# Value groups as two passes of 128 rows with a shared leftover, and a new slot order for ScalarE and VectorE

**Trace summary.** One profiled execution on the slowest core, in us unless ns is written; L12 is line 12 of the kernel. 1 busy time (PEld: TensorE's weight loads), 2 busy tenths in 40 slices (PEclk: granted clock), 3 DMA queues, 4 the chain that ended last, 5 costly groups with the idle time before them and its releaser, 6 DMA issues.

```text
span 287.9 us, 6741 instructions
## 1 busy us (share of the span) xinstructions
PE 264.8 (92%) x2143; PEld 214.1 (74%) x2145; DVE 216.4 (75%) x716; ACT 169.4 (59%) x397; POOL 126.3 (44%) x162
## 2 busy tenths in 40 slices
PE   8999999969999999999999999999786789999950
PEld 3799987667877977877787787787464369999940
DVE  3448996882978988888798898886894637889870
ACT  2884648673765865765676586576232247766630
POOL 4013735020336434443542633542623204989884
PEclk9999999997999999999999999999988699999995
DMA  3999999942114305314322231320330021222110
GB/s 107 350 397 420 378 386 386 286 107 69 38 54 119 88 24 127 88 30 106 89 58 77 74 101 34 86 73 12 83 75 9 19 56 42 68 59 69 41 36 8
DMA packets 17330, 34.02 MB, mean 118 GB/s; under 512 B 3037, under 2 KB 9663, under 8 KB 16976
## 3 DMA queue, kind: packets, MB, share of 16 engines
q1 hardware_dynamic: 15904, 31.19, 35.5%
q0 software_dynamic: 1248, 2.14, 2.3%
q10 hardware_dynamic: 144, 0.26, 0.3%
HBM read 11.61 MB, written 11.71 MB: 81 GB/s over the span
## 4 chain that ended last, share of the span: by engine, by line
PE 52%; SPq 20%; POOL 11%; issue 6%; DVE 5%; DMA 3%; ACT 1%; POOLq 1%; DVEq 0%; ACTq 0%
SPq L384 10%; PE b L764 10%; PE b L733 8%; POOL out L558 6%; PE b L684 5%; PE b L696 5%; POOL kp_all L567 5%; PE b L744 5%; PE b L697 5%; PE b L685 4%; PE b L686 4%; PE b L705 2%; SPq L422 2%; SPq L410 1%; SPq L408 1%
## 5 line engine op out<-in xcount | busy, mean ns | idle before, releaser
L937 ACT ACTIVATE kp_all<-b 128x512 f32<-128x512 f32 x64 | 33.5, 602 | 13.7 <-PE b L705 13.1
L1019 ACT ACTIVATE kp_all<-b,kp_all 128x128 f32<-128x128 f32 x92 | 26.3, 370 | 13.0 <-PE b L849 13.0
L522 POOL COPY z_all<-z_all 64x1024 f32<-64x1024 f32 x14 | 21.6, 1545 | 26.7 <-ACT z_all L947 26.2
L522 POOL COPY z_all<-x_in 64x1024 f32<-64x1024 f32 x16 | 18.8, 1174 | 30.5 <-ACT x_in L947 28.4
L764 PE MATMUL b<-z_all,pt_sb 128*64 128x128 f32 x512 | 31.5, 276 | 0.0
L947 ACT ACTIVATE x_in<-b 128x512 f32<-128x512 f32 x32 | 19.0, 594 | 19.7 <-PE b L686 18.5
L733 PE MATMUL b<-kp_all,x1t_all 128*64 128x512 f32 x128 | 30.3, 594 | 0.0
L764 PEld LDWEIGHTS b<-z_all,pt_sb 128*64 128x64 f32 x512 | 27.7, 137 | 2.3 <-issue 0.4
L696 PE MATMUL b<-ctxt_hi,a_hi 128*128 128x256 f32 x104 | 29.2, 311 | 0.0
L684 PE MATMUL b<-b_hi,ctxt_hi 96*128 96x512 f32 x64 | 28.3, 442 | 0.0
L697 PE MATMUL b<-ctxt_again,a_lo 128*128 128x256 f32 x104 | 27.1, 291 | 0.0
(11 more groups left out here) (148 smaller groups left out, 639.4 us busy)
## 6 DMA issues: line engine op xcount, KB each, us to landing
routed_rows<-pad_row SPq DMA_DIRECT2D x9, 990.0 KB, 22.3
z_all<-x_in SPq DMA_DIRECT2D x16, 256.0 KB, 3.5
z_all<-z_all SPq DMA_DIRECT2D x14, 256.0 KB, 3.7
ew_all<-in_experts SPq DMA_DIRECT2D x1, 2576.0 KB, 15.6
w_all<-in_w SPq DMA_DIRECT2D x1, 2048.0 KB, 20.1
kp_all<-routed_rows SPq DMA_DIRECT2D x23, 66.0 KB, 1.8
x_in<-in_x SPq DMA_DIRECT2D x2, 512.0 KB, 6.9
ctxt_left<-ctxt_lo SPq DMA_DIRECT2D x28, 32.0 KB, 1.9
```

Source lines behind the costliest of these rows:

```text
L522: g.tensor_copy(z_all[rows, p % 3, b, :, :], z_in[p % 2][rows, b, :, :]).then_inc(z_stay_ok, 1)
```

**Timings so far.**

| what | value |
|---|---|
| median of 3 runs | 291.18 us (289.3 to 291.83) |
| the profiled execution, its own time | 289.62 us |
| its span | 287.9 us |
| its mean granted TensorE clock | 0.962 |
| busy, share of the span | PE 92%, PEld 74%, DVE 75%, ACT 59%, POOL 44% |
| PE idle before the first transposes of probabilities (L744) | 2.2 us, ended by DMA split<-a_hi |

**Reference program.**

```python
x = layernorm(x + gelu_l2(x @ key_params.T) @ value_params)

q, k, v = heads(x @ Wq), heads(ctx @ Wk), heads(ctx @ Wv)      # per sequence: 64 queries, 64 keys
x = layernorm(x + merge(softmax(q @ k.T / 8) @ v) @ Wo + bo)

logits = x @ Wr + br
e, gate = argmax(logits), max(softmax(logits))
x = layernorm(x + gate * (gelu(x @ W1[e] + b1[e]) @ W2[e] + b2[e]))
```

**Change tried.** Value groups of the slots 0 to 12 are made as the key groups are: b is spread over 128 rows by six further transfers, each group has two passes of 128 rows, and the last 32 rows of four groups stand side by side. The expert weights are loaded in four parts inside the slots, no more in the opening, and the spread of a is issued ahead of that of the context. The router takes its logits from the residual before its norm (its weights are centred once, and the scale is applied to the logits), so its transpose waits for the residual alone; GpSimd applies the norm and copies the token's number. ScalarE copies all four value groups of the slot before at the start of a slot; VectorE makes the scores' softmax_begin before the moments. The last tiles are put in another order, and some small VectorE operations of the choice fall away.

```diff
+            def values_most(k):
+                o, q, j, g = bank_of(number[k]), k[1] // 2 % 2, k[1] % 2, k[2]
+                o = o.rearrange("p (a c d) -> p a c d", a=2, c=2)
+                pe.wait_ge(kz_ok, was_of(number[k]) + 1)
+                mm(o, ctxt_hi[:, q, P * j:P * (j + 1)], b_hi[:, :, 2 * g:2 * g + 2, :], start=True, stop=False)
+                mm(o, ctxt_again[:, q, P * j:P * (j + 1)], b_lo[:, :, 2 * g:2 * g + 2, :], start=False, stop=False)
+
+            def values_left(four):
+                q, j = four[0][1] // 2 % 2, four[0][1] % 2
+                for r, k in enumerate(four):
+                    rows = slice(THIRD * r, THIRD * (r + 1))
+                    o = bank_of(number[k]).rearrange("p (a c d) -> p a c d", a=2, c=2)
+                    mm(o, ctxt_left[rows, q, P * j:P * (j + 1)], b_left[rows, :, :, :], start=False, stop=True
+                       ).then_inc(kz_ps, 1)
...
 # SyncE
-            sp.dma_start(ew_all[:, :, :], experts).then_inc(experts_in_ok, 16)
-            sp.dma_start(w2_all[:, :, :, :], w2).then_inc(experts_in_ok, 16)
...
-            ctx_spread(1)
             sp.wait_ge(a_hi_ok, 4)
...
+            ctx_spread(1)
+            sp.wait_ge(b_lo_ok, 4)
+            sp.dma_start(b_hi[C:P, :, :, :].bitcast(F32), b_hi[0:THIRD, :, :, :].bitcast(F32)).then_inc(b_more_ok, 16)
...
+                if p % 2 == 1 and p < E:
+                    sp.dma_start(ew_all[:, p - 1:p + 1, :], experts[:, p - 1:p + 1, :]).then_inc(experts_in_ok, 16)
+                    sp.dma_start(w2_all[:, p - 1:p + 1, :, :], w2[:, p - 1:p + 1, :, :]).then_inc(experts_in_ok, 16)
...
 # GpSimd
+            def norm2(p):
+                pl.wait_ge(rs2_ok, p + 1)
+                wait(pl, scat_ok[p % 3], 16 * (p // 3))
+                g.tensor_scalar(row[:, p % 3, 0:D], r2[:, p % 2, :], mv2[:, p % 2, 0:1], rs2[:, p % 2:p % 2 + 1],
+                                ALU.subtract, ALU.mult).then_inc(x2_ok, 1)
+                g.tensor_copy(row[:, p % 3, TOKEN:TOKEN + 1].bitcast(I32), token_no[:, p:p + 1]).then_inc(number_ok, 1)
...
 # TensorE
             def x2_transpose(p):
-                pe.wait_ge(x2_ok, p + 1)
-                nc.tensor.transpose(bank[7][:, 0:P], row[:, p % 3, 0:D], ident[:, :]).then_inc(x2t_ps, 1)
+                pe.wait_ge(r2_ok, p + 1)
+                wait(pe, x2t_ok, p)
+                nc.tensor.transpose(x2t_bank_of(p), r2[:, p % 2, :], ident[:, :]).then_inc(x2t_ps, 1)
...
             def slot(p):
...
-                for n, g in enumerate(values_of(p)):
-                    if n == 2:
+                for n, k in enumerate(values_of(p)):
+                    if n == 2 and p < NT - 3:
                         x2_transpose(p)
-                    group(number[g])
+                    if p < NT - 3:
+                        values_most(k)
+                    else:
+                        group(number[k])
+                if p < NT - 3:
+                    values_left(values_of(p))
...
 # ScalarE
             def slot(p):
-                if p == NT - 3:
-                    prob_copy(p)
+                if p >= 1:
+                    for g in values_of(p - 1):
+                        group_copy(number[g])
+                prob_copy(p)
                 exps(p + 1)
-                if p >= 1:
-                    group_copy(number[values_of(p - 1)[3]])
-                if p != NT - 3:
-                    prob_copy(p)
                 for g in keys_of(p):
                     group_copy(number[g])
                 if p >= 1:
                     gate_exp(p - 1)
-                for n, g in enumerate(values_of(p)[:3]):
-                    if n == 2:
-                        x2t_copy(p)
-                    group_copy(number[g])
+                if p < NT - 3:
+                    x2t_copy(p)
+                else:
+                    for g in values_of(p)[:3]:
+                        group_copy(number[g])
...
 # VectorE
             def slot(p):
+                if p % 2 == 0 and p // 2 + 2 < CB:
+                    split_ctx(p // 2 + 2)
                 if p >= 1:
                     choose(p - 1)
-                if p % 2 == 0 and p // 2 + 2 < CB:
-                    split_ctx(p // 2 + 2)
+                if p >= 1:
+                    take_rank(p - 1)
                 softmax_end(p + 1)
-                if p >= 1:
-                    read_ranks(p - 1)
-                add_x1(p)
+                if p < NT - 3:
+                    add_x1(p)
+                softmax_begin(p + 2)
+                if p == NT - 3:
+                    add_x1(p)
                 stats2(p)
                 if p >= 1:
-                    finish_row(p - 1)
-                norm2(p)
-                softmax_begin(p + 2)
+                    gate(p - 1)
```

More of the change, by code:

```diff
@@ L73, in build_program @@
         expert_no = sb("expert_no", [P, E])
-        region_base = sb("region_base", [P, E])
+        skip_base = sb("skip_base", [1, E])
         token_no = sb("token_no", [P, NT], I32)
@@ L91, in build_program @@
         a_left = split[:, 4, :].rearrange("p (a c d) -> p a c d", a=2, c=2)
-        b_hi = sb("b_hi", [C, 2, HP, D], F32R)
+        b_hi = sb("b_hi", [P, 2, HP, D], F32R)
+        b_left = split[:, 5, :].rearrange("p (a c d) -> p a c d", a=2, c=2)
         ew_all = sb("ew_all", [P, E, EW])
@@ L137, in build_program @@
         pt_sb = sb("pt_sb", [P, HP, P])
-        r2 = sb("r2", [P, D])
+        r2 = sb("r2", [P, 2, D])
         st2 = sb("st2", [P, 6])
-        mv2 = sb("mv2", [P, 2])
+        mv2 = sb("mv2", [P, 2, 2])
         ve2 = sb("ve2", [P, 1])
-        rs2 = sb("rs2", [P, 1])
+        rs2 = sb("rs2", [P, 2])
+        wr_even = sb("wr_even", [P, E])
         row = sb("row", [P, 3, ROW])
@@ L213, in build_program, with x2t_bank_of, lg_bank_of, rank_bank_of @@
         lg_bank, rank_bank = bank[7][:, 384:392], bank[7][:, 400:408]
-        last_rank_bank = bank[6][:, 400:408]
+        end_bank, last_bank, count_bank = bank[6], bank[4], bank[5][:, 0:E]
+        def x2t_bank_of(p):
+            return (last_bank if p == NT - 1 else bank[7])[:, 0:P]
+        def lg_bank_of(p):
+            return last_bank[:, 384:392] if p == NT - 1 else lg_bank
+        def rank_bank_of(p):
+            if p == NT - 1:
+                return last_bank[:, 400:408]
+            return end_bank[:, 400:408] if p >= NT - 3 else rank_bank
         def o2_of(p):
@@ L243, in build_program @@
         ctxt_hi_ok, ctxt_lo_ok = sem("ctxt_hi_ok"), sem("ctxt_lo_ok")
+        b_more_ok = sem("b_more_ok")
         a_more_ok, ctx_more_ok = sem("a_more_ok"), [sem("ctx_more_ok0"), sem("ctx_more_ok1")]
@@ L253, in build_program @@
                                                           sem("rs2_ok"), sem("x2_ok"))
-        x2t_ps, x2t_ok, lg_ps, lg_ok, lmax_ok, lidx_ok, lidf_ok, oh_ok, ld_ok, lsum_ok = (
+        x2t_ps, x2t_ok, lg_ps, lg_ok, lmax_ok, lidx_ok, oh_ok, ld_ok, lsum_ok = (
             sem("x2t_ps"), sem("x2t_ok"), sem("lg_ps"), sem("lg_ok"), sem("lmax_ok"), sem("lidx_ok"),
[L256 to L259, removed]
+            sem("oh_ok"), sem("ld_ok"), sem("lsum_ok"))
+        rank_ps, seen_up, placed_ok, row_ok, pos_ok, number_ok = (
+            sem("rank_ps"), sem("seen_up"), sem("placed_ok"), sem("row_ok"), sem("pos_ok"), sem("number_ok"))
+        wr_ps, wr_ok = sem("wr_ps"), sem("wr_ok")
         scat_ok = [sem(f"scat_ok{n}") for n in range(3)]
@@ L272, in build_program @@
         out_ok = [sem(f"out_ok{n}") for n in range(U)]
-        CONSTS = 12
+        CONSTS, SEEN = 12, E + 5
         def wait(eng, s, n):
@@ L423, in _ @@
                                  a_hi[2 * THIRD:C, c, r:HP:4, :].bitcast(F32)).then_inc(a_more_ok, 16)
+            ctx_spread(1)
+            sp.wait_ge(b_lo_ok, 4)
+            sp.dma_start(b_hi[C:P, :, :, :].bitcast(F32), b_hi[0:THIRD, :, :, :].bitcast(F32)).then_inc(b_more_ok, 16)
+            sp.dma_start(b_lo[C:P, :, :, :].bitcast(F32), b_hi[THIRD:2 * THIRD, :, :, :].bitcast(F32)
+                         ).then_inc(b_more_ok, 16)
+            for r in range(4):
+                sp.dma_start(b_left[THIRD * r:THIRD * (r + 1), :, :, :].bitcast(F32),
+                             b_hi[2 * THIRD:C, :, 2 * r:2 * r + 2, :].bitcast(F32)).then_inc(b_more_ok, 16)
             z_apart(1)
@@ L470, in _ @@
                    allow_small_or_imprecise_dtypes=True).then_inc(const_ok, 1)
-            g.iota(region_base[:, :], [[REGION, E]], base=0, channel_multiplier=0,
+            g.iota(skip_base[:, :], [[REGION, E]], base=REGION, channel_multiplier=0,
                    allow_small_or_imprecise_dtypes=True).then_inc(const_ok, 1)
             g.memset(row[:, :, TOKEN + 1:ROW], 0.0).then_inc(const_ok, 1)
-            g.iota(tile_no[:, :, :], [[1, TILES], [0, E]], base=0, channel_multiplier=0,
-                   allow_small_or_imprecise_dtypes=True).then_inc(seen_ok, 1)
+            for e in range(E):
```

(204 more changed lines are left out.)

18 lines of the change are left out of this document (5 added, 13 removed).

**Outcome.** Slower: a run takes 0.95% more time than it did.

The changed kernel takes 293.6 us (median of 16 runs, 291.24 to 295.32) against 290.98 us of 16 runs of the kernel before: a ratio of 1.0095, 95% interval 1.006 to 1.013. It is slower by about 1%. The ratios in this document are taken from the fast runs of each kernel alone and can differ a little from the quotient of two medians. The profiled execution took 293.04 us, its span is 291.3 us, 3.4 more than before, at a mean granted clock of 0.952.

A forecast was written before the change was run, and what follows sets the result against it. TensorE was taken to bound the cross attention slots, busy for all 20.00 us of two. Gains of 4.5 us in the loop, 2.5 in the opening and 5 in the last tiles sum to 12, giving 279 us, range 273 to 286.

The forecast's parts named there:

- three gains: Loop of slots 4.5 us, end of the opening 2.5 us, last three tiles 5 us; sum 12 us.
- the one on the opening: End of the opening: with 4.6 MB out of the queue, TensorE's wait for a's spread and slow clock go; 2.5 us.
- the rings of other engines: Cross attention slots: what leaves TensorE leaves the time, unless another engine's ring grows past the slot of 10.24 us.
- strongest way to slower: Slots stretch to 11.3 us, costing 14 us in thirteen against 7.5 saved elsewhere; 298 us; chance of slower 0.06.
- VectorE's ring through GpSimd: In each slot: GpSimd's root, the choice, the ranks and the softmax, estimated near 9.8 us.
- The value passes: Slots: twelve passes of about 2.8 us become eight of 1.87 plus leftovers; some 0.45 us a slot, 5.9 in thirteen.
- The leftover: Slots: four value leftovers side by side take about 0.45 us, by the keys' leftover, which takes 0.5.
- The last three tiles: First transposes to count, 26.9 us: earlier transpose, overlapped choice, count without update of the seen; 5 us saved.
- The experts: Expert stage after the count: claimed unchanged, no gain booked.

**Why the prediction was wrong.**

The forecast was 279 us, from three gains that sum to 12 us; the measured time is 293.6 us.

The main cause of the measured outcome is one placement in the change: the expert loads, 4.6 MB in four parts, were put into the queue of SyncE directly ahead of the seven small transfers that spread the context for the next pair of tiles. In four of the thirteen slots (a slot is the work on one tile of 128 tokens) TensorE waits for the last of them, 8.4 us in all, and works at half clock for a while behind three of these waits; the four slots last 13.7 us longer than four others. With the loads moved behind the spread and nothing else changed the kernel takes 278.47 us, 15.1 less, and every wait for the spread is gone. With two loads of 64 bytes a row in the old place of the large ones it takes 278.91 us, so the loss comes with the bytes and not with the two issues. With only the large loads moved out of the opening into the slots, the kernel before goes from 291.19 to 296.55 us.

The step that failed is the one on the opening: it said that with 4.6 MB moved out of the queue there the wait for the spread of a and the slow clock behind it should go, and booked the move as a gain without asking what the bytes would stand in front of where they went: their price there was put at nothing, and only the rings of other engines were taken as what could lengthen a slot. The gain was right in kind: the first transposes start 1.8 us sooner, and the first slot lasts 9.83 us, not 11.60. But in the kernel before the slots have a transfer with a margin of about 1.4 us (issued until 133.91 us, landing in 1.9, used at 137.20), and 1.16 MB ahead of it in the same queue is more than that: the spread then starts 1.7 us later, its issues take 5.3 us and not 4.8, and TensorE goes on 3.3 us after the last one. The margin, though not the price of passing it, stands in the issues of that queue in the trace of before; the forecast reckoned with the queue in the opening alone.

The Trainium skill, "DMA: Bandwidth & Descriptors", section "Queues, rings and completion order", says that each DMA engine takes the descriptors of a queue in order. The traces are in keeping with it: the median landing of the 32 KB transfers of the spread is 3.4 us with the loads ahead of them and 1.9 with the loads behind. They don't prove it, as the loads were never issued at the same time from another queue.

The forecast's strongest way to slower named the wrong engines: ScalarE's late copies and VectorE's ring through GpSimd should stretch every slot to 11.3 us. With the loads behind the spread, ScalarE, VectorE and GpSimd have the same order as in the change, and the slots last 9.95 us with TensorE busy for all of 20.00 us.

The other terms, read where the waits don't stand in front of them:

- The value passes. The forecast had 0.45 us a slot and 5.9 us in thirteen, cut to 4.5 for doubts about the other rings. With three passes put back alone the slot goes from 9.95 to 10.23 us, so the gain is 0.29 us a slot, 3.7 in thirteen, and 2.0 us in the kernel's time. The leftover was put at 0.45 us by that of the keys. In the run with the loads behind the spread (its rows are below) the last wide pass starts at 120.04 and the router's product at 120.80; less 0.23 for that pass, the leftover costs 0.53: 0.44 from its own start, as forecast, and 0.09 because it starts later behind the pass. That product then takes 0.24 us until the next slot's transposes, where it took 0.14 behind the three passes. These two gaps of 0.1 us, which the forecast put at nothing, are nearly all of its miss for a slot, 0.45 less 0.29.

```profile
120.04 0.40 PE L746 MATMUL b<-split,ctxt_again 128*128 128x512 f32 x1
120.36 0.50 PE L754 MATMUL b<-split,ctxt_left 32*128 32x512 f32 x4
120.80 0.39 PE L843 MATMUL b<-wr_even,x2t 128*128 128x8 f32 x2
121.04 1.07 PE L802 MATMUL b<-ident,pn_sb 128*128 128x128 f32 x8
```

- The last three tiles. The forecast took 5 us from a stretch of 26.9 us. It measures 22.71 us in the changed kernel, 4.2 less, and 22.15 with the loads behind the spread, 4.8 less; with three value passes put back as well it is 21.05.
- The experts were said to be unchanged, and nearly are: 56.25 us against 56.47. But the stretch from the count to their first transpose grew from 6.66 to 8.00 us. There TensorE runs 24 matmuls that only keep it busy; they took 8.08 us at a granted clock of 0.66, and the first transpose stands behind them. With the loads behind the spread they took 6.48 us at 0.79, and the stretch 6.79. Why the clock was lower in the one trace was not tested.

The forecast sum of 12 us is close to what all the parts give without the misplaced loads, 291.19 less 278.47, 12.7 us. That it is so close is in part luck, as errors cancel: the value passes were too high (3.7 us in the slots against 4.5), the last tiles about right, and the opening with its first slot too low (3.3 us against 2.5, without the 0.3 us that each slot gained).

**What to carry to other kernels.**

A transfer that is moved out of one stage goes into another: before booking the gain, list what stands behind it in the queue where it lands, when that was issued and when it is used. Here the margin was about 1.4 us, and 1.16 MB ahead of small late transfers in each of four slots cost 13.7 us in all, while the same bytes behind them in the queue cost nothing that the timeline shows. In this kernel bulk loads that are needed much later belong behind the small transfers that the next step waits for.

**What the runs showed of the hardware.**

- A wait for a transfer cost more than its length. In slot 7 TensorE stood still for 2.41 us, then had a granted clock of 0.50 from 140.90 to 143.90; the slot was 4.0 us longer than its neighbours. Not every such wait brought the clock down: behind 1.98 us in slot 3 it was granted 1.00 (94.20 to 97.00), behind 1.54 us in slot 9 0.52 (164.50 to 168.00).
- Two issues by themselves were cheap. With two loads of 64 bytes a row ahead of the spread the kernel took 278.91 us, with none 278.47; with the 1.16 MB there 293.6.
- Four 32-row passes of 512 columns side by side cost 0.53 us, more than twice the 0.23 us of one pass that uses all rows, so replacing four passes by them saved 0.4 us and not the 0.7 that four side by side in the time of one would give.
